# Bias matmuls over 128 rows, and the z rows loaded behind the first stacking, in an attention and expert kernel

**Profiler page.** How to read it: one execution, slowest core, us unless ns; L and a number is a source line. 1 busy time by engine, 2 the same in 40 slices (tenths; PEclk the granted TensorE clock), 3 DMA queues, 4 the chain that set the end, 5 groups by cost and what they waited for, 6 DMA issues and landing times.

```text
span 2000.3 us, 37132 instructions
## 1 busy us (share of the span) xinstructions
PE 1897.0 (95%) x12939; PEld 1662.9 (83%) x12939; DVE 1152.6 (58%) x2280; ACT 688.5 (34%) x1301; POOL 390.3 (20%) x681
## 2 busy tenths in 40 slices
PE   4999999998499999999999999999999999999998
PEld 3776777776288989999999999999999999999997
DVE  4888888888377564444444444454444444444444
ACT  2667766766322222222222222222222222222222
POOL 4354555554300031100110110011011001100000
PEclk9999999999599999999999999999999999999999
DMA  4665656664100110010000001000100100000000
GB/s 86 87 93 85 92 87 98 81 92 62 54 2 0 42 44 1 0 43 1 0 21 22 1 0 42 1 0 0 43 1 0 42 1 0 0 1 12 21 21 32
DMA packets 75833, 65.53 MB, mean 33 GB/s; under 512 B 38138, under 2 KB 66916, under 8 KB 73700
## 3 DMA queue, kind: packets, MB, share of 16 engines
q1 hardware_dynamic: 75748, 64.40, 17.9%
HBM read 30.72 MB, written 8.39 MB: 20 GB/s over the span
## 4 chain that ended last, share of the span: by engine, by line
PE 71%; DVE 1%; ACT 0%; issue 0%; DVEq 0%; ACTq 0%
PE psum L1028 35%; PE psum L1015 35%; DVE stage L971 0%; DVE h_lo L919 0%; ACT h_raw L851 0%; PE psum L1055 0%; DVE h_hi L917 0%; PE psum L1075 0%; DVE x L927 0%; DVE w_lo L891 0%; ACT w_hi L843 0%; PE psum L1065 0%; DVE bit L965 0%; DVE x L993 0%; DVE tried L967 0%
## 5 line engine op out<-in xcount | busy, mean ns | idle before, releaser
L851 ACT ACTIVATE h_raw<-psum,b 128x512 f32<-128x512 f32 x512 | 351.9, 687 | 1085.9 <-PE psum L1015 1085.9
L917 DVE CAST h_hi<-h_raw 128x512 fp32r<-128x512 f32 x512 | 223.1, 436 | 692.1 <-ACT h_raw L851 689.0
L1028 PE MATMUL psum<-w_hi,h_hi 128*128 128x256 f32 x2048 | 575.8, 281 | 1.8 <-DVE h_lo L919 1.8
L1028 PE MATMUL psum<-w_hi,h_lo 128*128 128x256 f32 x2048 | 575.0, 281 | 0.0
L1028 PE MATMUL psum<-w_lo,h_hi 128*128 128x256 f32 x2048 | 574.5, 281 | 0.0
L1015 PE MATMUL psum<-x2T_hi,w_hi 128*128 (+1 forms) x1024 | 409.4, 400 | 4.9 <-DVE w_lo L891 4.9
L1028 PEld LDWEIGHTS psum<-w_lo,h_hi 128*128 128x128 f32 x2048 | 390.7, 191 | 19.0
L1028 PEld LDWEIGHTS psum<-w_hi,h_hi 128*128 128x128 f32 x2048 | 384.5, 188 | 26.1 <-DVE h_lo L919 3.9
L1015 PE MATMUL psum<-x2T_lo,w_hi 128*128 (+1 forms) x1024 | 405.1, 396 | 0.0
L1015 PE MATMUL psum<-x2T_hi,w_lo 128*128 (+1 forms) x1024 | 399.0, 390 | 0.0
L1028 PEld LDWEIGHTS psum<-w_hi,h_lo 128*128 128x128 f32 x2048 | 384.4, 188 | 0.0
(11 more groups left out here) (154 smaller groups left out, 1494.4 us busy)
## 6 DMA issues: line engine op xcount, KB each, us to landing
qk_stk<-qk_hi SPq DMA_DIRECT2D x32, 256.0 KB, 4.6
qk_stk<-qk_hi SPq DMA_DIRECT2D x64, 128.0 KB, 5.7
qk_stk<-qk_lo SPq DMA_DIRECT2D x64, 128.0 KB, 6.1
stage<-in_w1T SPq DMA_DIRECT2D x8, 1024.0 KB, 5.0
stage<-in_w2T SPq DMA_DIRECT2D x8, 1024.0 KB, 7.1
x<-in_x SPq DMA_DIRECT2D x16, 256.0 KB, 2.7
ctx_raw<-in_ctxT SPq DMA_DIRECT2D x16, 256.0 KB, 3.5
z_rows<-z SPq DMA_DIRECT2D x32, 128.0 KB, 3.5
```

The lines of the kernel that those rows point to most:

```text
L851: act.activation(h_raw[j % 2][:], h_bank[j % HB], ACT.Gelu_apprx_tanh, bias=b1_now[s][:, j:j + 1]).then_inc(gelu_done, 1)
L917: dve.tensor_copy(h_hi[j % HN][:], h_raw[j % 2][:]).then_inc(h_hi_done, 1)
L1028: last = pe.matmul(y_bank[y][:, c, :], a[j % HN][:, tok], m[s][:, j, :], start=(j == 0 and i == 0 and c % 2 == 0), stop=(j == JC - 1 and i ...
```

**Timings so far.**

- median of 3 runs: 2005.53 us (2004.92 to 2008.13)
- the profiled execution: 2002.05 us, span 2000.3 us
- stretch 120 to 520 us (attention), busy: PE 352.46, DVE 334.96, ACT 269.48, POOL 209.19 us
- ACT's waits before qk_hi there: 31.2 us on the stacking DMAs, 29.5 us on PE
- one batch: about 29.1 us (SyncE's stacking at 300.15, again at 329.27)
- starts of ordinary projection matmuls: 0.12 us apart (312.42, 312.54, 312.66)
- first half stacked, z rows' second half loaded: issued from 316.71 and at 315.44 us

**Reference program.**

```
x = x + layernorm_gb(z + layernorm(x))            # 16 batches of 256 tokens, D = 256
    q = layernorm(x) @ Wq.T + bq ; k = ctx @ Wk.T + bk ; v = ctx @ Wv.T + bv
    z = softmax(q k^T per head) v                  # 16 heads of 16, no scaling
x = x + sum_e gates_e * (gelu(layernorm(x) @ w1_e + b1_e) @ w2_e + b2_e)
    gates = logits where logits >= the 6144th smallest logit, else 0     # 8 experts, hidden size 1024
```

**Change tried.** The bias tiles are widened from 8 and 2 rows to 128, with zeros in the rows added (GpSimd fills them at the start, VectorE waits for that), so that the bias matmuls contract over 128 rows. `pick` becomes ident columns over all rows, and `one` 128 ones. In SyncE's queue the context load of batch b+2 and the stacking of the first half of batch b+1 now stand ahead of the load of the second half of batch b-1's z rows; the store of those rows stands between the two.

```diff
@@ -75,10 +75,10 @@
     beta = sb("beta", [P, TB, D])
     b_qk = sb("b_qk", [P, 2, KC])
     b_parts = sb("b_parts", [P, 2, 2, KC], F32R)
-    qk_bias = sb("qk_bias", [4 * KC, P], F32R)
-    v_bias = sb("v_bias", [2, D], F32R)
-    pick = sb("pick", [4 * KC, 2 * KC], F32R)
-    one = sb("one", [2, 1], F32R)
+    qk_bias = sb("qk_bias", [P, P], F32R)
+    v_bias = sb("v_bias", [P, D], F32R)
+    pick = sb("pick", [P, 2 * KC], F32R)
+    one = sb("one", [P, 1], F32R)
     tiny = sb("tiny", [P, 1])
 
     ctx_raw = sb("ctx_raw", [P, KC, S])
@@ -133,8 +133,8 @@
     w_loaded, b_loaded, x_loaded, ctx_loaded, t_loaded = (sem(n) for n in ("w_loaded", "b_loaded", "x_loaded", "ctx_loaded", "t_loaded"))
     stacked = [sem(f"stacked{h}") for h in range(2)]
     z_stored = [sem(f"z_stored{h}") for h in range(2)]
-    bias_split, b_parts_set, bias_turned, bias_set, tiny_set = (sem(n) for n in (
-        "bias_split", "b_parts_set", "bias_turned", "bias_set", "tiny_set"))
+    bias_zero, bias_split, b_parts_set, bias_turned, bias_set, tiny_set = (sem(n) for n in (
+        "bias_zero", "bias_split", "b_parts_set", "bias_turned", "bias_set", "tiny_set"))
     gate_set, const_set, in_root_done, after_root_done, xb_ready, x1_ready, v_pos_done, v_ready, ctx_hi_done, ctx_ready = (sem(n) for n in (
         "gate_set", "const_set", "in_root_done", "after_root_done", "xb_ready", "x1_ready", "v_pos_done", "v_ready", "ctx_hi_done", "ctx_ready"))
     exp_done, xT_hi_ready, qk_hi_ready, zT_ready, xres_ready, u_ready, xhat2_ready, xhat_ready, x2T_hi_ready, lgT_ready = (sem(n) for n in (
@@ -235,15 +235,16 @@
                 wait(sp, in_root_done, ROOT_STEPS * (b - 1 - FIRST) + STATS_READ)
                 alone(sp, sp_passed)
                 sp.dma_start(x1[:, col((b + 2) * TB, TB), :], x_in[:, col((b + 2) * TB, TB), :]).then_inc(x_loaded, 16)
-            if live(-1):
-                store_z(b - 1, 1)
-                load_z(b - 1, 1)
             if live(2):
                 wait(sp, ctx_ready, b + 2)
                 alone(sp, sp_passed)
                 sp.dma_start(ctx_raw[:], io["ctxT"][:, col(b + 2), :, :].rearrange("p o c q -> p (o c) q")).then_inc(ctx_loaded, 16)
+            if live(-1):
+                store_z(b - 1, 1)
             if live(1):
                 stack(b + 1, 0)
+            if live(-1):
+                load_z(b - 1, 1)
             if live(1):
                 stack(b + 1, 1)
             if live(0):
@@ -260,6 +261,8 @@
     @block.gpsimd
     def _(pool):
         pool.memset(gate_raw, 0.0).then_inc(gate_set, 1)
+        pool.memset(qk_bias[:].bitcast(F32), 0.0)
+        pool.memset(v_bias[:].bitcast(F32), 0.0).then_inc(bias_zero, 1)
         for h in range(2):
             pool.memset(qk_stk[h][:].bitcast(F32), 0.0)
         pool.memset(one[:].bitcast(F32), 1.0)
@@ -477,7 +480,7 @@
         v_hi, v_lo, v_low = u[0:2, 1, :], xhat2[0:2, 0, :], xhat2[0:2, 1, :]
         dve.tensor_copy(split[0], b_qk[:])
         dve.tensor_copy(v_hi.bitcast(F32R), u[0:2, 0, :])
-        dve.tensor_tensor(pick[:], ident[0:4 * KC, 0:2 * KC], ident[0:4 * KC, 2 * KC:4 * KC], ALU.add).then_inc(bias_split, 1)
+        dve.tensor_tensor(pick[:], ident[:, 0:2 * KC], ident[:, 2 * KC:4 * KC], ALU.add).then_inc(bias_split, 1)
         dve.wait_ge(tiny_set, 1)
         dve.tensor_scalar(tiny[:], tiny[:], 1e-30, None, ALU.mult).then_inc(tiny_set, 1)
         dve.wait_ge(bias_split, 1)
@@ -486,9 +489,10 @@
         dve.wait_ge(bias_split, 2)
         dve.tensor_scalar(v_low, v_lo, ident[0:2, 1:2], None, ALU.mult).then_inc(bias_split, 1)
         dve.wait_ge(bias_split, 3)
-        dve.scalar_tensor_tensor(v_bias[:], v_hi, ident[0:2, 0:1], v_low, ALU.mult, ALU.add)
+        dve.wait_ge(bias_zero, 1)
+        dve.scalar_tensor_tensor(v_bias[0:2, :], v_hi, ident[0:2, 0:1], v_low, ALU.mult, ALU.add)
         dve.wait_ge(bias_turned, 1)
-        dve.tensor_copy(qk_bias[:], back[0:4 * KC, 0, 0:P]).then_inc(bias_set, 1)
+        dve.tensor_copy(qk_bias[0:4 * KC, :], back[0:4 * KC, 0, 0:P]).then_inc(bias_set, 1)
         dve.wait_ge(const_set, 1)
 
         def minus_max(at):
@@ -594,15 +598,15 @@
             wait(pe, ctx_ready, n + 1)
             half = slice(h * P, (h + 1) * P)
             three(turn[:, 0, :], [((w_hi["q"][:, c, half], w_lo["q"][:, c, half]), (xT_hi[:, c, :], xT_lo[:, c, :])) for c in range(KC)],
-                  [(qk_bias[:], pick[:, h:h + 1].to_broadcast([4 * KC, S]))])
+                  [(qk_bias[:], pick[:, h:h + 1].to_broadcast([P, S]))])
             three(turn[:, 1, :], [((w_hi["k"][:, c, half], w_lo["k"][:, c, half]), (ctx_hi[:, c, :], ctx_lo[:, c, :])) for c in range(KC)],
-                  [(qk_bias[:], pick[:, KC + h:KC + h + 1].to_broadcast([4 * KC, S]))]).then_inc(qk_full, 1)
+                  [(qk_bias[:], pick[:, KC + h:KC + h + 1].to_broadcast([P, S]))]).then_inc(qk_full, 1)
 
         def values(n):
             for i in range(TB):
                 tok = slice(i * P, (i + 1) * P)
                 last = three(turn[:, i, :], [((ctx_hi[:, c, tok], ctx_lo[:, c, tok]), (w_hi["v"][:, c, :], w_lo["v"][:, c, :])) for c in range(KC)],
-                             [(one[:].to_broadcast([2, P]), v_bias[:])])
+                             [(one[:].to_broadcast([P, P]), v_bias[:])])
             last.then_inc(v_full, 1)
 
         def score(b, h, j):
```

**Outcome.** The edit cost 3.0% of the run time.

The changed kernel took 2065.35 us (median of 6, 2064.01 to 2066.61) beside 2005.22 us for the kernel before: a ratio of 1.0299, interval 1.0286 to 1.0312. It is slower, as forecast, but by 60 us where 17 were forecast, and above the range of 2000 to 2040 us.

What follows compares the result with a forecast made beforehand. The prediction took a loop from one qk_lo to the next through the late z load to set the batch, 30.5 us instead of 29.1: about +20 us over 14 batches, some 3 given back, so 2022 us, range 2000 to 2040.

Steps and rivals of the forecast that it cites:

- The late load and its loop: Attention stage, SyncE's queue: z load behind five stacking transfers, add 6.7 us later, batch 30.5 us instead of 29.1, about +20 us.
- The rest of the loop: From ScalarE's normalisation, forecast about 329.3 instead of 326.86, to the next qk_lo: only the first projection's saving taken off.
- The wide biases: TensorE's bias matmuls over 128 rows: 0.3 to 0.4 us each, six per batch, some 2 us; alone 15 to 30 us.
- The strongest way to the other side: SyncE's queue: load overtakes stacking, root chain keeps slack, TensorE's saving counts nearly whole, about 1980 us; chance of faster 0.16.

**Why the prediction was right in direction and wrong in size.**

**The main cause.** The z rows' second half is loaded behind the five stacking transfers instead of ahead of them. GpSimd's add into t starts 9.5 us after the first stacking transfer is issued, VectorE waits 4.0 us for t and ScalarE 1.5 us for the roots, TensorE runs dry for 3.4 and 2.2 us, and its granted clock falls to 0.50 for some 10 us of a batch. Put back ahead of the stacking, with the context load left in its early place, this one load takes the kernel from 2065.35 to 2006.38 us, 59 of the 60 us lost. The queue's new order without the wide biases took 2067.67 us, so they have no part in the loss.

**The late load and its loop: right.** The forecast had GpSimd's add start 9.1 us after the stacking begins, its root chain last 4.9 us, ScalarE's normalisation wait for the chain and VectorE's statistics for the add. Measured in the changed kernel: 9.52 us to the add, 4.87 us from there to the last root, and both waits are there. The reason given, the order of SyncE's queue, is only part of it: issued by ScalarE while the stacking is under way, the same load still took 4.2 to 5.4 us to land, where it is 5.9 us behind the stacking in SyncE's queue and 2.1 us in the kernel before.

**The rest of the loop: this step failed.** From ScalarE's normalisation to the next batch's stacking the forecast's 30.5 us leave some 16.5 us: the old 17.5 us up to the next `qk_lo`, less about 1 us for what the wide biases save on the first projection (0.67 us when measured). That segment measured 19.48 us (325.77 to 345.25), because TensorE works through its first part at half clock: the attend matmuls take 1.94 us instead of 1.07, a group of four transposes 1.05 instead of 0.60. The forecast priced the stall as waiting only and left the clock out. With matmuls added that hold the clock at 1.00, the same segment was 16.99 us, the batch 31.66 us instead of 34.11, and the kernel took 2029.20 us, near the forecast 2022: the clock is worth 36 of the 43 us by which the forecast was short. That the rest comes so near is partly luck: 31.66 us is 1.2 us more than the forecast batch of 30.5, some 16 us over the 14 batches that it counted, but the kernel took only 7 us more than forecast. The Trainium skill, "TensorE: Matmul & The Clock Gate", "Part 1: The HAM clock gate", says that activity is what releases the throttle; this trace agrees, 0.50 after the stall and 1.00 once the engine has been at work again.

**The wide biases: right for TensorE, wrong for the time.** The forecast was 0.3 to 0.4 us per bias matmul, 2 us of TensorE's time a batch, and 15 to 30 us if made alone, since ScalarE waits for the ends of these groups. For TensorE it came so: a projection takes 1.64 us instead of 2.31, the values 1.67 instead of 2.34, three such groups a batch. The Trainium skill, "TensorEngine Tiling (Array Packing)", "Key Properties", says that a change of tiling mode drains TensorE; the start distances of 0.21 and 0.30 us around the narrow matmuls, 0.12 and 0.11 around the wide ones, would fit it, but no run shows that the narrow ones run in another mode. The step from there to the time failed: made alone the wide biases took 2018.17 us against 2006.54. Two other waits take up what is saved. The first half's stacking is issued behind the store and the load of z in SyncE's queue, not when `qk_lo` is written: 1.4 us later in the kernel before, 2.2 us with the wide biases. And ScalarE must wait for that stacking before it writes the next `qk_hi`; the earlier projection lengthened this wait from 2.44 to 4.26 us, TensorE was idle for 2.87 us, and its clock fell here too (0.95 over the stretch 160 to 480 us, 0.99 before). With the load ahead of the stacking, the context load ahead of both, and matmuls added to hold the clock, the kernel took 1994.84 us, but the 0.6 us that its batches of 28.53 us gain come from the context load's new place: from the first stacking to the next store of z it is 25.45 us, 25.41 before, and from that store to the next stacking 3.08 us, 3.71 before. Only where ScalarE issues the load, and the stacking follows `qk_lo` after 0.2 us, do most batches fall to 27.7 us; how much of that is the wide biases, no run shows, as none has the narrow ones in that order.

**How the 59 us divide.** With the clock held at 1.00 by added matmuls in both (46 a batch with the late load, 26 with the load in front), the late load costs 2029.20 − 1994.84 = 34 us; the other 25 us of the 59 are what the late load costs through the clock, beyond the clock's loss in the kernel with the load in front.

**The strongest way to the other side**, the load overtaking the stacking for about 1980 us, did not happen in SyncE's queue. Issued by ScalarE 0.8 to 0.9 us after the first stacking transfer, the load still took 4.2 to 5.4 us to land, but the add came 3.1 to 4.3 us earlier in the batch, and the kernel took 1989.47 us.

**What to carry to other kernels.**

Before a small load is moved behind a large transfer, look up who waits for it and how much slack that engine has: here the add that needs 128 KB started 9.5 us after the first stacking transfer instead of 1.0 us, and VectorE, ScalarE and TensorE then stood still in every batch looked at. When a change lets TensorE run dry in the middle of dense work, count the stall twice, as a wait and as the work done afterwards at half clock. And time saved on a busy engine is gained only if what is waited for next (here the stacking, which SyncE issues behind the store and load of z, and which frees `qk_hi`) comes earlier too.

**What was not expected of the hardware.**

- A stall that looks small decides over the clock: in the kernel with the load in front, stalls of 1.9 and 1.05 us at the same point of the batch kept the clock at 1.00 in some batches (28.6 us) and lost it in others (30.0 us, a mean clock of 0.94). What decides between the two, these runs do not show. Matmuls whose results nobody uses made two kernels faster, by 36 us (2065.35 to 2029.20) and by 12 us (2006.38 to 1994.84).
- A load from another engine's queue, issued 0.8 to 0.9 us behind the first of five stacking transfers, needed 4.2 to 5.4 us to land, where the z load alone took a median of 2.0 to 2.1 us. The Trainium skill, "DMA: Bandwidth & Descriptors", "Issuing engines are not separate DMA queues", says that transfers started by different engines run on the same DMA engines and interleave; the 4.2 to 5.4 us agree with that.
